# State-space sweep: x projection, split and dt projection in other slots of the pipeline

## The diff under test

In the queue of ScalarE the split moves from slot 11 to 12, the rounding from the end of slot 12 to slot 13 ahead of the decays, and the two magnitudes from slots 12 and 13 to 13 and 14; Silu and softplus are written first in slots 11 and 15 instead of last in 10 and 14. On TensorE the x projection moves from slot 11 to 12 and the dt projections from 12 and 13 to 13 and 14. On VectorE the two halves of the split move from slots 12 and 13 to 13 and 14.

```diff
--- before.py
+++ after.py
@@ -714,6 +714,10 @@
                                 skip(a)
                             if a is not None and slot in (6, 7):
                                 silu_z(slot - 6, a)
+                            if n is not None and slot == 11:
+                                silu_x(n)
+                            if n is not None and slot == 15:
+                                softplus(n)
                             if b is not None:
                                 if slot == 13:
                                     keep_gates(b)
@@ -725,7 +729,7 @@
                             if n is not None:
                                 if slot in XIN:
                                     keep_x(XIN[slot], n)
-                                if slot == 11:
+                                if slot == 12:
                                     split_x(n)
                             if y is not None:
                                 for m in KEYS_POST.get(slot, ())[:1]:
@@ -740,6 +744,8 @@
                             if y is not None:
                                 for m in KEYS_POST.get(slot, ())[1:]:
                                     key_square(m, y)
+                            if n is not None and slot == 13:
+                                round_rest(n)
                             if a is not None and slot + 1 <= NS - 1:
                                 decay(slot + 1, a)
                             if b is not None and slot == 5:
@@ -750,15 +756,10 @@
                             if n is not None:
                                 if slot == 7:
                                     modulate1(n)
-                                if slot == 10:
-                                    silu_x(n)
-                                if slot == 12:
-                                    round_rest(n)
+                                if slot == 13:
                                     magnitude(0, n)
-                                if slot == 13:
+                                if slot == 14:
                                     magnitude(1, n)
-                                if slot == 14:
-                                    softplus(n)
                         if n is not None:
                             keep_split(a, n)
                             decay(0, n, a)
@@ -1022,8 +1023,8 @@
                             if n is not None:
                                 if slot == 7:
                                     turn1(n, s)
-                                if slot in (12, 13):
-                                    dt_proj(slot - 12, n, s)
+                                if slot in (13, 14):
+                                    dt_proj(slot - 13, n, s)
                         if n is not None:
                             spread(0, 0, n, a)
                         if y is not None:
```

## The computation

```python
xz = x @ in_proj_w
xb, zb = jnp.split(xz, 2, axis=-1)
xb = conv(xb) + conv_b                     # depthwise, 4 taps
xb = silu(xb); zb = silu(zb)
x_dbl = xb @ x_proj_w                      # gives dt (16), Bm (16), Cm (16)
dt = softplus(dt @ dt_proj_w + dt_proj_b)
decay = exp(dt[..., None] * A)             # 16 states per channel
inp = dt[..., None] * Bm[:, :, None, :] * xb[..., None]
# scan over time: h = decay * h + inp;  y = sum over the states of h * Cm
y = y + xb * D
out = y * zb @ out_proj_w
```

## The kernel as it stood

| | |
|---|---|
| median of three runs | 3742.65 us (3737.98 to 3744.9) |
| the profiled execution's own time | 3745.51 us |
| its span in the trace | 3743.7 us |
| TensorE matmul busy | 2983.1 us (80%) |
| VectorE busy | 2811.9 us (75%) |
| ScalarE busy | 1951.7 us (52%) |
| GpSimd busy | 888.1 us (24%) |
| mean granted TensorE clock | 0.906 |

### Its profile

The page is one execution under the profiler, slowest core; times in us unless marked ns, Lnnn a source line. Parts: engine busy times, 40 slices in busy tenths (PEclk is TensorE's granted clock), DMA queues, the critical chain, the costliest instruction groups (busy, mean ns, idle before and its releaser), DMA issues. The chain is left out here.

```text
span 3743.7 us, 53483 instructions
## 1 busy us (share of the span) xinstructions
PE 2983.1 (80%) x15912; PEld 2180.7 (58%) x15912; DVE 2811.9 (75%) x4814; ACT 1951.7 (52%) x4744; POOL 888.1 (24%) x590
## 2 busy tenths in 40 slices
PE   2476888888888878888888958888888888888886
PEld 1164565556555645655566726666666666666665
DVE  3989888988898898889889336666666666666664
ACT  3466657666666766576667434333333333333332
POOL 0433333333333333333333000111111111111111
PEclk6588989999899989999999989999999999999988
DMA  2000000000000000000000010000000000000000
GB/s 99 7 4 13 16 19 3 18 15 10 12 18 15 3 18 15 18 3 18 15 10 7 16 70 14 22 19 15 15 15 15 15 15 15 15 15 15 15 8 10
DMA packets 49771, 64.31 MB, mean 17 GB/s; under 512 B 3584, under 2 KB 36416, under 8 KB 49184
## 3 DMA queue, kind: packets, MB, share of 16 engines
q1 hardware_dynamic: 47392, 54.93, 4.6%
q10 hardware_dynamic: 2304, 8.46, 0.6%
HBM read 41.78 MB, written 21.60 MB: 17 GB/s over the span
## 5 line engine op out<-in xcount | busy, mean ns | idle before, releaser
L788 POOL TENSOR_TENSOR acc<-acc,zz 128x1024 f32<-128x1024 f32 x256 | 607.6, 2373 | 1119.5 <-DVE h L1103 1058.5
L1103 DVE TENSOR_TENSOR_SCAN h<-dec,u 128x1024 f32<-128x1024 f32 x256 | 585.4, 2287 | 13.2 <-issue 4.9
L917 PEld LDWEIGHTS bank<-one_sb,hid 128*128 128x128 f32 x4096 | 485.6, 194 | 12.8 <-ACT hid L654 0.9
L917 PE MATMUL bank<-one_sb,hid 128*128 128x128 f32 x4096 | 484.2, 276 | 0.5 <-ACT hid L654 0.5
L865 PE MATMUL bank<-S,pick_sb 96*128 96x512 bf16 x512 | 210.7, 417 | 269.1 <-DVE zz L1115 150.8
L622 ACT ACTIVATE dec<-dt,aneg 128x512 f32<-128x512 f32 (+1 forms) x512 | 341.2, 722 | 70.1 <-DVE h L1103 54.6
L158 POOL TENSOR_SCALAR n_ve<-n_mv 128x4 f32<-128x4 f32 x96 | 54.3, 566 | 1361.1 <-DVE n_mv L141 1361.1
L1115 DVE TENSOR_TENSOR zz<-h,bank 128x1024 f32<-128x1024 f32 x256 | 312.5, 1221 | 21.1 <-issue 5.8
L865 PEld LDWEIGHTS bank<-S,pick_sb 96*128 96x128 bf16 x512 | 50.2, 98 | 471.9 <-DVE zz L1115 221.7
L1096 DVE TENSOR_TENSOR u<-dtx,bank 128x1024 f32<-128x1024 f32 x256 | 310.1, 1211 | 0.3 <-PE bank L865 0.3
L654 ACT ACTIVATE hid<-banks,one_sb 128x512 f32<-128x512 f32 x304 | 208.0, 690 | 103.4 <-PE bank L917 59.1
(11 more groups left out here) (265 smaller groups left out, 7072.8 us busy)
## 6 DMA issues: line engine op xcount, KB each, us to landing
kv_dram<-Gs ACTq DMA_DIRECT2D x16, 516.5 KB, 3.1
kvl<-kv_dram SPq DMA_DIRECT2D x16, 516.5 KB, 3.5
xs<-in_x SPq DMA_DIRECT2D x16, 256.0 KB, 2.8
x<-in_x SPq DMA_DIRECT2D x16, 256.0 KB, 2.9
x_dram<-x SPq DMA_DIRECT2D x16, 256.0 KB, 2.1
h_dram<-hT SPq DMA_DIRECT2D x16, 256.0 KB, 2.0
h<-h_dram SPq DMA_DIRECT2D x16, 256.0 KB, 2.6
x2s<-x_dram SPq DMA_DIRECT2D x16, 256.0 KB, 2.7
```

The lines of the kernel that those rows point to most:

```text
L788: pool.tensor_tensor(acc[:, :, :], acc[:, :, :], zz[:, k % 2, :, :], ALU.add)\
L917: last = pe.matmul(bank1(f"down{e}")[:, j * D:(j + 1) * D], hid[:, e % 2, f, j * P:(j + 1) * P], w2[:, e, f, :], start=(f == 0), stop=(f = ...
L1103: dve.tensor_tensor_scan(h[:, :, :].rearrange("p g t -> p (g t)"), dec[:, k % 2, :, :].rearrange("p g t -> p (g t)"), u[:, :, :].rearrange ...
```

## Measured

Faster: a run takes 3.0% less time than it did.

The changed kernel takes 3628.97 us (median of four runs, 3625.01 to 3633.96) against 3741.66 us before: a ratio of 0.970 (95% interval 0.9683 to 0.9717), 112.7 us less. The profiled execution's own time is 3629.41 us, its span 3627.6 us. The forecast was 3658 us, between 3612 and 3705.

A forecast was written before the change was run, and what follows sets the result against it. TensorE's 6.4 us a step was taken as the bound; VectorE's 8.7 - 1.4 - 1.6 = 5.7 us a step, times 15 steps, gave 85 us less and so 3658 us, between 3612 and 3705.

The forecast's parts named there:

- The chain that the prediction named: VectorE's waits at both halves of the split, 8.7 us a step, begin on TensorE, whose x projection stands 4.66 us for Silu.
- The statement that Silu and softplus keep their places: In ScalarE's queue Silu and softplus stay where they are and only their lines move; no size given.
- The 1.4 us: Wait per step estimated to stay at VectorE's first half of the split, since ScalarE does decays and an exponential ahead.
- The softplus term: New VectorE wait at softplus of about 1.6 us a step, the old slack, because the magnitudes come a slot later.
- The bound from TensorE: TensorE loses its 4.66 us wait and some 1.7 us of slow matmuls, 6.4 us a step; the gain stays under that.
- The strongest way to the other side: Split waits as long as now, softplus a slot later: 3.8 us a step, 57 us, making 3800 us; slower given 0.05.

## Review

### Why the prediction was right, and too small

**The main cause.** In the first sweep VectorE is the engine that the others wait on, and it had two holes in each step, both at the split of the x projection's result. Over 13 steps it waited 59.1 us at the first half and 54.2 us at the second; after the change it waits 12.0 us at the first, none of note at the second and 3.0 us at softplus. These 13 steps became 8.2 us shorter in the mean, 106.8 us in all, while VectorE's busy time in them hardly changed (1487.0 and 1490.7 us); with the two steps ahead of them, which save 1.1 and 4.8 us, that is the measured 112.7 us.

**That both moves are needed** was shown, not only argued. With the x projection alone moved by a slot the kernel took 3686.21 us, half the gain over the kernel before (3744.85 us in these comparisons): the wait at the second half went from 58.2 to 7.2 us over all 16 batches, the one at the first stayed (70.6 and 75.1 us). With everything moved but the x projection it took 3748.18 us, no gain: the wait at the split turned into one of 6.4 us at the weighting, for a broadcast behind the projection on TensorE, and some 3 us stayed at the split. With everything moved but VectorE's part of the split it took 3768.51 us, a loss: VectorE stood still for ScalarE's table load, decays and exponential. The projection alone gives 1.5% and the rest alone nothing (ratio 1.0012, 0.9998 to 1.0026); together they give 3.0%.

**The chain that the prediction named held for one of the two waits.** It said that both begin on TensorE, which stood 4.66 us for Silu in the step that it read (4.3 us in the mean of 13 steps), with expert products behind it that were ready. For the second half this held: with the projection alone moved, TensorE no longer stood there, ScalarE no longer stood for their down products (4.25 us in a middle step of the kernel before), the rounding that the second half needs came sooner, and the wait went. For the first half it did not: the wait stayed with TensorE running on, since the way from Silu through the projection to the split was no shorter (ScalarE began the split 3.8 us behind the end of Silu, and 3.9 us in the kernel before), and it went only when VectorE took the split a slot later as well. The projection was not second-last in its slot either: two up products and the down products of the experts stood behind it. The Trainium skill, "TensorE: Matmul & The Clock Gate", section "Step-by-step: what each phase is for", says that matmuls stay in program order and only weight loads are pulled ahead. On the matmuls the traces agree: in both kernels whose x projection waits for Silu the next expert product begins only behind it, in the kernel before at 1274.69 us, with the projection at 1271.91 us. No run here shows a weight load pulled ahead over that wait.

**The statement that Silu and softplus keep their places** in ScalarE's queue held: the lines were moved from the end of one slot to the start of the next, with nothing between. What did change is what stands ahead of softplus, and this bears on the next point.

**The terms that were mis-sized.** The prediction left 1.4 us a step at the first half of the split and added 1.6 us at softplus, 8.7 - 3.0 = 5.7 us a step or 85 us in all. Measured were 0.92 us and 0.23 us in the mean of 13 steps. The 1.4 us is met in three of them (1.37 to 1.47 us); in the other ten the wait is 0.75 to 0.94 us. The softplus term is the step that failed: the size of the old slack was put down as the size of the new wait, with no working from the operations that move. These rows show them, ScalarE's in a middle step of the kernel before and then of the changed kernel, where VectorE's last scan ahead of dt starts at 1300.71 and at 1226.20 us:

```profile
1299.11 1.32 ACT L622 ACTIVATE dec<-dt,aneg 128x512 f32<-128x512 f32 x2
1300.33 1.05 ACT L604 ACTIVATE cv<-cv 128x1024 f32<-128x1024 f32 x1
```

```profile
1225.25 1.33 ACT L622 ACTIVATE dec<-dt,aneg 128x512 f32<-128x512 f32 x2
1226.48 0.67 ACT L598 ACTIVATE xpad<-bank,one_sb 128x512 f32<-128x512 f32 x1
1227.05 0.68 ACT L599 ACTIVATE cv<-bank,one_sb 128x512 f32<-128x512 f32 x1
1227.77 1.06 ACT L604 ACTIVATE cv<-cv 128x1024 f32<-128x1024 f32 x1
```

The second magnitude (L598, L599) now stands between the decays (L622) and softplus's exponential (L604), which starts 2.52 us behind the decays' start instead of 1.22 us. The decays start 0.95 us ahead of the scan instead of 1.60 us; in most steps that difference is 0.4 us. So softplus comes 1.7 to 2.0 us later against the scan, the slack of 1.6 us takes up most of it, and a wait of 0.2 to 0.4 us is left.

Two more things stood in no term. Small waits ahead of the weighting, 10.6 us over the 13 steps, fell to 0.2 us. And the first two of the 15 steps save less than a full one. So a full step saves 8.22 us and not 5.7, and 13 x 8.22 + 1.09 + 4.80 = 112.7 us. The measured time lies in the stated range because the range was wide enough for these errors, not because the sum was right.

**The bound from TensorE was none.** The prediction put TensorE's share at 4.66 us of waiting and 1.7 us of slower matmuls, 6.4 us a step, and kept the gain below it. In the 13 full steps these two came to 4.3 and 1.9 us a step, near what it said, and the step still became 8.2 us shorter. The rest on TensorE is busy time in other groups, among them the expert products behind the projection, which had run slowly too (in a middle step the first of them took 1.42 us before and 0.80 us after): its busy time in all fell by 3.8 us a step. Its waits for VectorE's state inputs and weightings fell by 1.1 us a step, and new waits of 1.0 us a step for the experts' relus on ScalarE came. One wait and one group of matmuls do not limit the step.

**The strongest way to the other side** was a split that waits as before with softplus a slot later, 3800 us. A split that VectorE takes too soon is what the run with VectorE's split left in place shows, at 3768.51 us; it waits longer there than in the kernel before, 107.3 us against 70.6 us over all 16 batches, and the changed kernel avoids it because VectorE takes the split a slot later too.

**What stays open.** TensorE's granted clock from slot 11 to softplus is 1.00 of full speed in the changed kernel and 0.92 in the kernel before. The loss lies at the wait: in the kernel before the clock is 0.74 in the 12.9 us around the projection and 1.00 in the 27.3 us after that. It is not the main cause on its own: with the x projection alone moved its matmuls had the full clock, and the wait at the first half of the split did not shrink. How much of that run's gain is the wait on TensorE and how much the clock was not separated. The moves of the dt projections and the magnitudes were not tried alone, so that they were needed is not shown.

### What to carry to other kernels

Where queues run in program order, an operation that waits for another engine holds up everything written behind it; look at what stands behind it, as the cost can appear on a third engine (here VectorE paid for TensorE's wait through ScalarE). When a round trip is moved by a slot, move its producer and its consumer together: here the first wait stayed with the producer alone moved, turned into another one with all but the producer moved, and grew with all but VectorE's consumer moved. In sizing the waits that such a move leaves or creates, add up the operations that newly stand ahead on the same queue (here one pair of 1.3 us) and subtract the slack; neither the slack nor a whole slot is the size of the wait.

### What the runs showed of the hardware

The x projection's matmuls, the same instruction on the same shapes, had a median of 1061 ns in the two kernels where TensorE stood 4 to 5 us ahead of them (the kernel before, and the one with the projection put back), and 592 ns in the changed kernel and in the one with the projection alone moved. Their weight loads went from 333 ns to 192 ns with them. TensorE's granted clock tells why. In a middle step of the kernel before it is 0.50 of full speed, the level of 1.2 GHz, from 1271.90 to 1275.70 us, where the projection runs right after TensorE stood 4.66 us; from 1278.00 to 1305.30 us, with TensorE busy again, it is 1.00, 2.4 GHz. In the changed kernel it is 1.00 from 1207.70 to 1209.60 us, where the projection runs with no wait ahead. So a wait on TensorE was paid for again in the instructions behind it: 3.77 us for four matmuls instead of 1.88 us.

A change of ScalarE's function table took 1.28 us wherever it stood, and two of them lie around Silu in each step: one ahead of it, one ahead of the next decays. The Trainium skill, "ScalarE: Activation LUTs", section "What ACT_TABLE_LOAD costs", gives about 1283 ns for the load, with which the traces agree, and about 1380 ns more for a drain. The drain does not show here: in the changed kernel the relu ahead of a load ends at 1207.78 us, the load begins at 1207.80 and the decays at 1209.09 us. The measurement decides, and 1.28 us is what a switch cost in this chain.
